# Output rows of nodes made in the convolutions by TensorE and ScalarE, not by GpSimd in the attention loop

**Trace summary.** One profiled execution on the slowest core, in us unless ns is written; L12 is line 12 of the kernel. 1 busy time (PEld: TensorE's weight loads), 2 busy tenths in 40 slices (PEclk: granted clock), 3 DMA queues, 4 the chain that ended last, 5 costly groups with the idle time before them and its releaser, 6 DMA issues. The chain is left out here.

```text
span 2282.0 us, 51072 instructions
## 1 busy us (share of the span) xinstructions
PE 1534.2 (67%) x14080; PEld 1155.9 (51%) x14080; DVE 1743.5 (76%) x5827; ACT 1185.5 (52%) x3585; POOL 1591.6 (70%) x1813
## 2 busy tenths in 40 slices
PE   5820089999999999999916999945555567630000
PEld 1200078788788888888814777735444444420000
DVE  7999678899898999999878999968888677740000
ACT  6930078888888888888714666623333233310000
POOL 0037688888888888888614666757776777777776
PEclk9965589999999999999957999965656555555555
DMA  6539677777776777777503655534444555631110
GB/s 167 148 131 345 233 158 184 174 179 180 186 177 184 181 177 184 180 184 178 160 14 102 167 165 165 170 86 130 130 131 124 107 105 106 103 62 40 40 40 33
DMA packets 422979, 325.80 MB, mean 143 GB/s; under 512 B 70831, under 2 KB 377362, under 8 KB 419732
## 3 DMA queue, kind: packets, MB, share of 16 engines
q1 hardware_dynamic: 386480, 230.75, 37.2%
q0 software_dynamic: 31360, 63.55, 14.5%
q10 hardware_dynamic: 4882, 28.42, 3.1%
HBM read 193.31 MB, written 132.49 MB: 143 GB/s over the span
## 5 line engine op out<-in xcount | busy, mean ns | idle before, releaser
L891 POOL DMA_INDIRECT att_xsd<-xt,ends_i x392 | 415.9, 1061 | 95.4 <-issue 90.2
L1217 DVE TENSOR_TENSOR att_kvm<-att_rel,att_rel_in 128x1024 f32<-128x1024 f32 x196 | 239.7, 1223 | 58.3 <-PE att_rel L1091 53.7
L1107 PE MATMUL att_proj<-att_hm,w_kv 128*128 128x128 f32 x1568 | 240.0, 276 | 0.0
L1854 POOL DMA_INDIRECT conv_row<-t,idx x196 | 186.6, 952 | 73.3 <-issue 53.7
L1725 POOL DMA_INDIRECT conv_row<-ta,idx x196 | 185.2, 945 | 70.6 <-issue 44.5
L1859 POOL DMA_INDIRECT out_dram<-conv_res,out_i x196 | 192.7, 983 | 59.8 <-issue 58.2
L1107 PEld LDWEIGHTS att_proj<-att_hm,w_kv 128*128 128x128 f32 x1568 | 207.5, 193 | 0.0
L1010 ACT ACTIVATE att_nhb<-att_nxr 128x128 f32<-128x128 f32 x391 | 168.7, 478 | 32.8 <-DMA att_noh<-node_hot 32.4
L1495 POOL TENSOR_TENSOR edge_glm<-edge_gl,edge_mask 128x1536 f32<-128x1536 f32 (+1 forms) x56 | 155.9, 2785 | 28.6 <-ACT edge_gl L1517 21.1
L1876 ACT ACTIVATE conv_row<-conv_row,ats 128x128 f32<-128x128 f32 x196 | 78.3, 401 | 177.4 <-DMA conv_row<-t,idx 177.2
L1020 ACT ACTIVATE att_hh<-att_xsd 128x128 f32<-128x128 f32 x392 | 169.0, 478 | 0.0
(11 more groups left out here) (273 smaller groups left out, 4778.0 us busy)
## 6 DMA issues: line engine op xcount, KB each, us to landing
xt<-xr ACTq DMA_DIRECT2D x23, 1173.0 KB
att_nxr<-xt SPq DMA_DIRECT2D x97, 262.0 KB
att_mask_in_t<-type_row SPq DMA_DIRECT2D x196, 128.0 KB
ta<-att_nx SPq DMA_DIRECT2D x97, 256.0 KB
out_dram<-att_not SPq DMA_DIRECT2D x97, 256.0 KB
xr<-in_x_dram SPq DMA_DIRECT2D x20, 1088.0 KB, 11.2
xd_rows<-att_xsd SPq DMA_DIRECT2D x196, 65.5 KB
edge_xr<-xd_rows SPq DMA_DIRECT2D x28, 458.5 KB
```

The source lines that it names most:

```text
L891: pool.indirect_dma_start(out=xsd[:, v, k, :], out_offset=None, in_=xt, in_offset=bass.IndirectOffsetOnAxis(ap=ends_i[:, n, k:k + 1], axis ...
L1107: nc.tensor.matmul(kvc[:, e], w_kv[:, t, e], hm[:, w, 0, t - 1], start=False, stop=False)
L1217: dve.tensor_tensor(kvm[:, w], relp, rel_in[:, v, BLOCKS[k % RT]:BLOCKS[k % RT] + 1].rearrange("p (o q) e -> p o q e", o=1).to_broadcast([ ...
L1854: pool.indirect_dma_start(out=row[:, n % RW2, :], out_offset=None, in_=t1, in_offset=bass.IndirectOffsetOnAxis(ap=idx[:, 1, n:n + 1], axis ...
```

**Timings so far.**

- median of 3 runs: 2281.28 us (2279.78 to 2283.52)
- profiled execution: 2283.66 us, span 2282.0 us
- busy: PE / DVE / ACT / POOL: 1534.2 / 1743.5 / 1185.5 / 1591.6 us
- additions of b2's row on POOL (L906): 196, 143.0 us, mean 730 ns
- their stores to `out`: 97 of 256 KB and one of 168 KB
- gathers, convolution 1 (L1725) / 2 (L1854): 196 each, 185.2 / 186.6 us busy
- scatters (L1859): 196, 192.7 us busy

**Reference program.**

```python
h = relu(layernorm(x))                       # x: 50000 x 128 f32, 25000 edges sorted by dst
x = x + _L0_gnn_ref(h, node_type, edge_index, edge_type, ...)   # typed attention over the edges
h = relu(layernorm(x))
x = x + _L1_gnn_ref(h, W1, b1, W2, b2, src, dst)                # two graph convolutions
return x

def _graph_conv(h, src, dst, W, b):
    h = h * rsqrt(clip(out_degree, 1))[:, None]
    agg = segment_sum(h[src], dst)
    agg = agg * rsqrt(clip(in_degree, 1))[:, None]
    return relu(agg @ W + b)
...
```

**Modification.** GpSimd's addition, its two buffers and the store leave the attention loop. Both convolutions load the node rows of `ta` again, half of the 98 groups in each (256 KB a group, two buffers). TensorE adds into one PSUM bank the rows (times the identity, f32, 512 columns) and rectified b2 (three bf16 parts of it, summed by a constant matrix). ScalarE copies the bank to one of two output buffers, and SyncE's queue stores it. The product bank `pm` has three slots instead of four. The scatters wait for a semaphore that is raised when all these stores have landed.

```diff
--- before.py
+++ after.py
@@ -812,7 +812,6 @@
             noh = [lb(f"noh{b}", [P, NJ * P], BF16) for b in range(RO)]
             nhb = lb("nhb", [P, 2, 2, D], F32)
             nx1 = [lb(f"nx1{b}", [P, NJ, D], F32) for b in range(RB)]
-            not_ = [lb(f"not{b}", [P, NJ, D], F32) for b in range(2)]
             nst = lb("nst", [P, 2, 6], F32)
             nmv = [lb(f"nmv{b}", [P, NJ, 2], F32) for b in range(2)]
             nve = lb("nve", [P, NJ], F32)
@@ -844,11 +843,10 @@
             nx_in = [ls(f"nx_in{b}") for b in range(RN)]
             noh_in = [ls(f"noh_in{b}") for b in range(RO)]
             nx1_out = [ls(f"nx1_out{b}") for b in range(RB)]
-            not_out = [ls(f"not_out{b}") for b in range(2)]
             nhb_done, c_ready, res_done, gb_ready = ls("nhb_done"), ls("c_ready"), ls("res_done"), ls("gb_ready")
             nst_done, mv1_done = ls("nst_done"), ls("mv1_done")
             ve_done, rs_done, r1_done = ls("ve_done"), ls("rs_done"), ls("r1_done")
-            y_done, x1_step, x1_done, not_done = ls("ny_done"), ls("nx1_step"), ls("nx1_done"), ls("not_done")
+            y_done, x1_step, x1_done = ls("ny_done"), ls("nx1_step"), ls("nx1_done")
             STEPS = ET + 12
 
             def on(k):
@@ -896,16 +894,6 @@
                             v = k % RX
                             pool.wait_ge(got[v], k // RX * 32 + 32)
                             pool.tensor_copy(ats[:, place_of(k)], xsd[:, v, :, C_SO:C_IDX + 1]).then_inc(ats_ready, 1)
-                        u = s - 6
-                        if on(u):
-                            g, j0 = u // 2, u % 2 * 2
-                            js = slice(j0, j0 + len(tiles_of(u)))
-                            pool.wait_ge(x1_done, u + 1)
-                            if g >= 2 and j0 == 0:
-                                pool.wait_ge(not_out[g % 2], g // 2 * 16)
-                            pool.tensor_tensor(not_[g % 2][:, js], nx1[g % RB][:, js],
-                                               rb2_all[:].rearrange("p (o d) -> p o d", o=1).to_broadcast([P, len(tiles_of(u)), D]),
-                                               ALU.add).then_inc(not_done, 1)
                         c = (s - 2) // 2
                         if s % 2 == 0 and og(c):
                             b = c % 2
@@ -963,12 +951,6 @@
                             sp.dma_start(xd_rows[n * P:(n + 1) * P], xsd[:, v, 1, 0:NW]).then_inc(spilled[v], 16)
                         if s % 2 == 0 and og(s // 2 + 1):
                             node_load(s // 2 + 1)
-                        g = (s - 9) // 2
-                        if s % 2 == 1 and og(g):
-                            n0, j = g * NJ * P, jn(g)
-                            sp.wait_ge(not_done, 2 * g + 2)
-                            rows = (min(N, n0 + j * P) - n0) // j
-                            sp.dma_start(out[n0:n0 + rows * j].rearrange("(p j) d -> p j d", j=j), not_[g % 2][0:rows, 0:j]).then_inc(not_out[g % 2], 16)
                         g = (s - 8) // 2
                         if s % 2 == 0 and og(g):
                             n0, j = g * NJ * P, jn(g)
@@ -976,8 +958,6 @@
                             sp.dma_start(ta[EP + n0:EP + n0 + j * P].rearrange("(p j) d -> p j d", p=P), nx1[g % RB][:, 0:j]).then_inc(nx1_out[g % RB], 16)
                     for u in range(RX):
                         sp.wait_ge(spilled[u], 16 * ((ET - u + RX - 1) // RX))
-                    for b in range(2):
-                        sp.wait_ge(not_out[b], 16 * (NGR // 2))
                     for b in range(RB):
                         sp.wait_ge(nx1_out[b], 16 * ((NGR - b + RB - 1) // RB))
 
@@ -1231,7 +1211,6 @@
                             dve.wait_ge(nhb_done, a + 1)
                             if g >= RB:
                                 dve.wait_ge(nx1_out[g % RB], g // RB * 16)
-                                dve.wait_ge(not_done, 2 * (g - RB) + 2)
                             dve.tensor_tensor(nx1[g % RB][:, js], nhb[:, a % 2, 0:n], cp[:, 0:n], ALU.add).then_inc(res_done, 1)
                         u = s - 5
                         if on(u):
@@ -1684,7 +1663,50 @@
         R = 14
         CHUNKS = ET // R
         keep = sb("keep", [P, EP], BF16)
+        HALF_BASE = NGR // 2
+        BB = 2
         idx = sb("idx", [P, 2, ET], I32)
+
+        rb2_parts = sb("rb2_parts", [P, D], BF16)
+        parts_sum = sb("parts_sum", [P, P], BF16)
+        rest = sb("rest", [P, 2, D], F32)
+        base_in = [sb(f"base_in{b}", [P, NJ, D], F32) for b in range(BB)]
+        base_out = [sb(f"base_out{b}", [P, NJ, D], F32) for b in range(BB)]
+
+        def base_rows(g):
+            n0, j = g * NJ * P, min(NJ, NT - g * NJ)
+            return n0, j, (min(N, n0 + j * P) - n0) // j
+
+        def base_load(sp, g, summed, first, base_here):
+            n0, j, _ = base_rows(g)
+            i = g - first
+            if i >= BB:
+                sp.wait_ge(summed, i - BB + 1)
+            sp.dma_start(base_in[i % BB][:, 0:j], ta[EP + n0:EP + n0 + j * P].rearrange("(p j) d -> p j d", p=P)).then_inc(base_here[i % BB], 16)
+
+        def base_store(sp, g, copied, first, base_gone):
+            n0, j, rows = base_rows(g)
+            i = g - first
+            sp.wait_ge(copied, i + 1)
+            sp.dma_start(out[n0:n0 + rows * j].rearrange("(p j) d -> p j d", j=j), base_out[i % BB][0:rows, 0:j]).then_inc(base_gone[i % BB], 16)
+
+        def base_sum(pe, psum, g, summed, copied, first, base_here):
+            _, j, _ = base_rows(g)
+            i = g - first
+            pe.wait_ge(base_here[i % BB], i // BB * 16 + 16)
+            if i >= 1:
+                pe.wait_ge(copied, i)
+            nc.tensor.matmul(psum[:, 0:j], ident[:], base_in[i % BB][:, 0:j], start=True, stop=False)
+            nc.tensor.matmul(psum[:, 0:j], parts_sum[:], rb2_parts[:].rearrange("p (o d) -> p o d", o=1).to_broadcast([P, j, D]),
+                             start=False, stop=True).then_inc(summed, 1)
+
+        def base_copy(act, psum, g, summed, copied, first, base_gone):
+            _, j, _ = base_rows(g)
+            i = g - first
+            act.wait_ge(summed, i + 1)
+            if i >= BB:
+                act.wait_ge(base_gone[i % BB], i // BB * 16)
+            nc.scalar.activation(base_out[i % BB][:, 0:j], psum[:, 0:j], ACT.Copy).then_inc(copied, 1)
 
         def first_convolution():
             with ExitStack() as ctx:
@@ -1706,8 +1728,14 @@
                 nm = [lb(f"nm{b}", [P, B], F32) for b in range(3)]
                 eps = lb("eps", [P, 1], F32)
                 pT = lp("pT", [P, 4, 512], F32)
-                pm = lp("pm", [P, 4, 512], F32)
+                PM = 3
+                pm = lp("pm", [P, PM, 512], F32)
+                base_ps = lp("base_ps", [P, NJ, D], F32)
+                parts_set = ls("parts_set")
                 idx_ready, eps_set = ls("idx_ready"), ls("eps_set")
+                base_here = [ls(f"base_here{b}") for b in range(BB)]
+                base_gone = [ls(f"base_gone{b}") for b in range(BB)]
+                summed, copied = ls("summed"), ls("copied")
                 got = [ls(f"got{u}") for u in range(RW1)]
                 keep_in = [ls(f"keep_in{c}") for c in range(CHUNKS)]
                 stored = [ls(f"stored{u}") for u in range(R)]
@@ -1728,6 +1756,8 @@
 
                     @block.sync
                     def _(sp):
+                        for g in range(BB):
+                            base_load(sp, g, summed, 0, base_here)
                         for n in range(ET + LAG):
                             if n < ET and n % R == 0:
                                 c = n // R
@@ -1737,8 +1767,14 @@
                             if k >= 0:
                                 sp.wait_ge(v_ready, k + 1)
                                 sp.dma_start(t1[k * P:(k + 1) * P], res[:, k % R]).then_inc(stored[k % R], 16)
+                            if k >= 0 and k % B == 0 and k // B + BB < HALF_BASE:
+                                base_load(sp, k // B + BB, summed, 0, base_here)
+                            if k >= 0 and k % B == B - 1:
+                                base_store(sp, k // B, copied, 0, base_gone)
                         for u in range(R):
                             sp.wait_ge(stored[u], 16 * CHUNKS)
+                        for b in range(BB):
+                            sp.wait_ge(base_gone[b], 16 * ((HALF_BASE - b + BB - 1) // BB))
 
                     @block.scalar
                     def _(act):
@@ -1753,10 +1789,14 @@
                                 n = b * B + j
                                 nc.scalar.activation(row[:, n % RW1], row[:, n % RW1], ACT.Relu, bias=nm[b % 3][:, j:j + 1],
                                                      scale=sc[b % 3][:, j:j + 1]).then_inc(normed, 1)
+                            base_copy(act, base_ps, b, summed, copied, 0, base_gone)
 
                     @block.tensor
                     def _(pe):
```

(61 more changed lines are left out.)

**Effect.** The kernel now needs 9.6% more time.

The changed kernel takes 2501.37 us (median of 8 runs, 2494.48 to 2505.45) against 2281.41 us; the ratio is 1.0961, 95% interval 1.0947 to 1.0975. The profiled execution spans 2502.5 us instead of 2282.0, so 220.5 us are to be found.

What follows compares the result with a forecast made beforehand. It took TensorE to pace the attention loop and GpSimd's gathers the convolutions, with store waits to slow the second convolution. Sum: 2281 - 10 (attention) + 190 (second convolution) + 20 (first) + 4 (scatters) = 2485 us, range 2370 to 2560.

Steps and rivals of the forecast that it cites:

- the ring: Second convolution: each store waits for the one before it to land, 9.1 us per four tiles instead of 5.0, about 190 us.
- Size of a turn: Second convolution: store 3.5 us, issuing 0.7, copy 0.6, sum 2.2, then transpose, scan, results, semaphores; 9.1 us, 47 turns.
- scatters that wait for the last store: End of the second convolution: scatters begin 8 us later, partly inside the 190 us; 4 us in the sum.
- TensorE's throughput: Second convolution: TensorE busy only 135.8 of 194 us at half clock, so by throughput the new work might fit.
- a ring over two groups: First convolution: store waits as in the second, near 11 us against 10.4 us, plus small setup operations; 20 us.
- The attention loop: TensorE sets the pace; removing GpSimd's additions and stores gains 10 us, from less DMA traffic and fewer store waits.

**Why the time rose, and where the prediction held and missed.**

**The main cause.** In the second convolution the store of group j (the j-th 256 KB of node rows, one for every four edge tiles 4j to 4j+3) is queued behind a row load that waits for the result of tile 4j+5. That result is made after the transpose of tile 4j+8, which stands in TensorE's queue behind the sum of group j+2; that sum waits for ScalarE's copy of group j+1, and this copy needs the buffer of group j-1, so its store landed. So every store waits for the landing of the one before it. The changed kernel pays 9.7 us for each four tiles, in 44 turns one behind the other, where GpSimd's gathers need 5.0 us. From the stage's first gather to the first scatter it takes 458.7 us instead of 246.4, and that is 212 of the 220 us. About 57 of the 212 lie behind the last gather: gathers run up to 28 tiles ahead, but the first scatter waits for the last store, so the ring is paid to its end (57.9 us instead of 1.3). Queueing the stores two groups earlier, with no work or byte changed, took the kernel from 2501.4 to 2354.0 us; a third output buffer, with the stores left in place, took it to 2357.9 us. Both change only the ring, and both gave back about two thirds of the loss; the last third has another cause, told below.

**Size of a turn: right, slightly low.** The forecast had this ring, link by link, at 9.1 us a turn, from a store of 3.5 us, 0.7 us of issuing, a copy of 0.6 us, a sum of 2.2 us and 2.1 us for transpose, scan, result and semaphores, and 190 us for 47 turns, plus 4 us for scatters that wait for the last store. The stage lost 212 us. The turn read from the trace is 9.4 us. Its store lands 3.85 us after it is issued, issuing takes 0.8 us, the copy 0.61 us, the f32 part of the sum 2.05 us and its small part 0.43 us, and all the rest 1.6 us. Over 44 turns the mean is 9.7 us with a mean store of 4.1 us, as some need 5 to 6 us. So the landing time was sized 0.6 us too low and the sum 0.3 us too low (2.2 us was said to be four times 0.63 us, which is 2.5 us), and the rest 0.5 us too high. The last four of the 49 groups have no turn of their own. Of the landing time the Trainium skill, page "DMA: Bandwidth & Descriptors", section "Latency and other measured facts", says that the latency of HBM is the dominant part of a transfer's fixed cost and grows from 0.2 us on average to 2 us at high load. These traces agree in direction: 3.5 to 6.2 us to landing in the changed kernel at a DMA share of 0.45, and 4.1 to 17.7 us with three output buffers at 0.89; they do not tell a longer latency from a longer wait for a full engine.

**TensorE's throughput: rightly set aside.** The forecast said that the work would fit by throughput and that the order of waits would not let it. With the f32 sum left out and every wait kept, the kernel still took 2424.1 us, 142 us above the kernel before.

**The first convolution: too much, and the wrong reason.** The forecast put 20 us on a ring over two groups, near 11 us a turn against 10.4 us for eight gathers, with small set-up operations in it. The stage's gathers took 243.7 us before and after, 10.0 us for eight of them (the 10.4 us stands in no row), so that ring does not set the pace. What it does cost lies at the two ends: about 2 us for the set-up, as GpSimd waits 13.5 us instead of 11.2 for its first indices, and 9.2 us between the last gather and the next stage. Of these, 7.8 us are a last result that comes later behind the last gather, and only 1.4 us a longer wait behind it for the last store. Which wait makes the results lag was not tested.

**The attention loop: gain too high.** The forecast gave it 10 us; the removal alone, with nothing added in the convolutions, took 2281.2 us against 2282.1 us, and its trace shows about 3 us. In the changed kernel GpSimd's busy time between 400 and 1000 us fell from 507.1 to 418.6 us while TensorE stayed busy for 589 of 600 us, so GpSimd only waited longer. This miss of 7 us and that of 9 us in the first convolution have opposite signs; that they nearly cancel in the total is luck.

**What the forecast did not see: a second limit under the ring.** With the stores queued earlier the kernel is still 72 us slower than before, and the DMA engines are 0.91 busy at only 163 GB/s in the second convolution. In the first they carry 231 GB/s at 0.80 in the same kernel, and the gathers keep their pace. The difference is the gathers' packets: 130 ns each in the first convolution of the kernel before, 246 ns in the second, and 382 ns there with the stores queued earlier. Letting the second gather the first one's rows as well brought them to 135 ns and the kernel to 2300.2 us, so 54 of the 72 us are that. The 18 us left are the two stages' ends, 11 us and 5 us in that kernel's trace: the first stage's last result comes 21.4 us behind its last gather instead of 10.1, and in the second the scatters wait for the last store. Three input and three output buffers on top of the earlier stores, which would have hidden a slow landing, gave only 11 us (2343.0 us) at a DMA share of 0.95, so it is capacity that is short rather than depth. In the changed kernel this limit lies hidden: the ring leaves its DMA engines only 0.45 busy.

**What stays open.** The second convolution reads 61% of its gathered rows from one and the same row, the one that all sources without an edge into them share. The kernel that gathered the first one's rows changed the table and the indices together, so it shows that packets from these rows of this table are slow, and not whether the shared row or the table's place is the reason. Other orders of stores in the first convolution were not tried.

**What to carry to other kernels.**

Before work is moved into a stage whose engines seem half idle, write down for each new buffer who frees it, and follow that wait through every in-order queue until it comes back to itself; the sum of the latencies round the ring, divided by the tiles that one turn moves, must stay below the present pace. Here the closing link was a store queued behind a wait for later results; moving it up or adding one buffer opened or loosened the ring. Then count the DMA engines' time by what a packet costs in that stage, not by bytes: here 246 ns against 130 ns for equal packets of gathers meant that added transfers which fitted in one stage did not fit in the other.

**What the runs showed of the hardware.**

Gather packets of equal size (2 KB) took 130 ns of a DMA engine in one stage and 246 ns in the next, and 382 ns there once the engines were 0.91 busy (0.516 x 16 x 150 us / 3239). TensorE was granted 0.90 of its clock in the first convolution with the sums added, where the kernel before had 0.60 (both between 1520 and 1760 us); in the second convolution, where the ring made it stop and start, it had 0.64 (before: 0.50), and an f32 sum of 512 columns took 2.05 us at the 1.2 GHz level. With the stores moved some of these sums ran at the 2.4 GHz level and took 1.02 us.
